# Plain float32 operands in three layers of a graph network, and four transposes of a tile in one run

## The chip, the cores and the metric

The kernel runs on the 8 cores of one Trainium2 chip. Each core computes one of the 8 graphs of the batch, by itself, with the same program. The time is the device time of the slowest core in microseconds. A core has TensorE (PE; its weight loads stand as PEld), VectorE (DVE), ScalarE (ACT), GpSimd (POOL), the queues that issue DMAs (SP's among them), SBUF of 128 partitions, and PSUM of eight banks of 512 float32 columns into which TensorE writes.

## What is computed

Four layers over a graph of N = 2048 nodes with D = 64 features and a 2048 x 2048 adjacency matrix; after each, `x = layernorm(x + layer(x, adj))`.

```python
# layer 0 (NODES)
Wh = h @ W;  e = leaky_relu((Wh@a[:64])[:,:,None] + (Wh@a[64:])[:,None,:], 0.2)
h = elu(softmax(where(adj > 0, e, -9e15), -1) @ Wh + h @ W_res);  layernorm, gamma, beta
# layer 1 (LINE): softmax over the columns
s = x @ W1 + b1;  l = leaky_relu((s@a1+ba1)[:,None,:] + (s@a2+ba2)[:,:,None], 0.01)
ret = elu(softmax(where(adj > 0, l, -9e15), axis=1) @ s)
# layer 2 (ATTEND): 4 heads
scores = leaky_relu(q @ k.T / 8, 0.2) - 1e10 * (1 - adj)
out = leaky_relu(mean_heads(softmax(scores, -1) @ v), 0.2)
# layer 3 (COSINE)
cos = beta * (x @ x.T) / (norm_i * norm_j + bias) - 1e9 * (1 - adj)
out = softmax(cos, axis=1) @ x
```

## The kernel before

Everything stays on the core: the mask in SBUF as one byte an entry, the nodes as 16 tiles of 128 rows, in G = 4 groups of four. The order of the instructions of each engine is written out by hand, and semaphores tie the engines together. An engine takes its instructions in that order.

**Row layers** (`rows_tensor`, `rows_scalar`, `rows_vector`: NODES with 16 steps, ATTEND with 4 heads x 16 = 64). A step n handles one tile of 128 rows against all 2048 columns. In ATTEND its scores are 8 matmuls of 512 columns (L820, L821), since each operand is a pair of float32r numbers: `feat_high` and `feat_low`, with the high part in the upper and the low part in the lower 64 partitions of the stationary side. They write banks 0 to 3. VectorE adds the mask and finds the row minimum (L1021, two halves), ScalarE bends (L920) and takes the exponential (L935), TensorE transposes the 16 blocks of 128 columns (L840, four chunks of four, one bank each), VectorE and ScalarE copy the chunks to `turned` (L1032; in ATTEND chunk 0 by ScalarE, L943), and TensorE multiplies two tiles at a time with the nodes (L857, half of the blocks in each step) and, after 4 or 8 tiles, with the weights (`fold`, L870). ScalarE copies each product (L953). Scores run three steps ahead. In ATTEND the transposes, queries and folds take turns in three banks (4, 5, 6), in NODES in five. Each step in which n % 4 is 3, up to n = 47, also makes a quarter of the next head's query (L830, L831), which ScalarE copies (L962) and VectorE splits (L452). In a step ScalarE first copies the last step's query, then takes the exponential of the next tile, then copies a product (in even steps), then chunk 0, then bends.

TensorE's order in a step is this:

```python
transposes(n, range(0, r.chunks - 1))
scores(n + AHEAD[layer])
transposes(n, range(r.chunks - 1, r.chunks))
next_query(n)
```

followed by the fold, if one is due, and the product. Before each chunk `await_bank` waits for the copy that frees its bank.

**Column layers** (`columns_tensor`, `columns_scalar`, `columns_vector`: LINE and COSINE, 16 steps). TensorE turns the mask by fp8 matmuls with an identity (L1167); in COSINE it first puts the scaled products of the features there (L1163, per half tile 4 float32r matmuls of 512 columns). VectorE combines (L1279, L1297) and finds the extremum, ScalarE takes the exponential (L1221), and TensorE multiplies with normalized values (L1179, float32, the two halves of its columns holding one product each). In COSINE ScalarE makes most reciprocals as a logarithm and an exponential (L1214, L1217), VectorE the others (L1313).

**Between layers**, `pass_on` interleaves finishing steps of a layer with `prepare_*` of the next, group by group: TensorE turns the group's nodes (f = 0, L337), ScalarE copies the high part (L374) and VectorE makes the low part (L394) (f = 1), TensorE multiplies with `wide`, a weight column repeated over the array (f = 2, L360, L361), ScalarE copies that to a row over all partitions (f = 3, L384), VectorE takes its multiple (f = 4, L404). In COSINE ScalarE also makes a scaled copy (L373), VectorE its low part (L391), and f = 2, 3 are the norms (L351, L378). `own_tensor` (L428, L429) multiplies a group's features with `own_w`, for the bias per row and the values, which `own_vector` (L442 to L448) takes over. `prepared` (L456) makes an engine wait for all of it at the start of a layer. For NODES x lands already turned, in a slot of `probs_t`.

Of the kernel before, what the change touches and what calls it, by code (L numbers as in the profile page):

```python
# [5 lines left out]
F32 = mybir.dt.float32  # L6
F32R = mybir.dt.float32r
# [8 lines left out]
P = 128  # L16
# [31 lines left out]
def build(nc, x, x_turned, adj, kept, upper_weights, upper_biases, lower_weights, out):  # L48
# [14 lines left out]
    with ctx:  # L63
# [20 lines left out]

        feat_high = sb("feat_high", [P, N], F32R)
        feat_low = sb("feat_low", [P, N], F32R)

# [29 lines left out]
        wide = [sb(f"wide{layer}", [P, P], F32R) for layer in range(2)]  # L117
        own_w = [sb("own_w0", [P, D + 2], F32R), sb("own_w1", [P, D + 2], F32R), sb("own_w2", [P, HEADS], F32R)]
        mix_w = sb("mix_w", [P, HEADS, P], F32R)
        query_bias = sb("query_bias", [P, HEADS])  # L120
# [12 lines left out]
        held = tmp_b[:, :, :].rearrange("p t d -> p (t d)")  # L133
# [7 lines left out]
        x_rows = probs_t[:, 2, 0:N]  # L141
# [22 lines left out]
        low_rows = slice(D, P)  # L164
        wide_made = [bank(6)[:, 0:P], bank(7)[:, 0:P]]
# [7 lines left out]
        halved = sem("halved")  # L173
        low_made = sem("low_made")
# [39 lines left out]
        def begin_scalar(act):  # L214
# [3 lines left out]
            act.activation(wide[0][:], wide_made[0], ACT.Copy).then_inc(halved, 1)  # L218
# [7 lines left out]
            act.activation(wide[1][:], wide_made[1], ACT.Copy).then_inc(halved, 1)  # L226

            act.wait_ge(evened, 1)
            act.activation(own_w[0][:], w0_sb[:, D:2 * D + 2], ACT.Copy).then_inc(halved, 1)
            act.activation(own_w[1][:], w1_sb[:, 0:D + 2], ACT.Copy).then_inc(halved, 1)  # L230
            act.activation(line_bias[:, 2:3], line_bias[:, 1:2], ACT.Copy, scale=-SHRINK)

        def begin_vector(dve):
# [10 lines left out]
            for layer in range(2):  # L244
                dve.wait_ge(halved, layer + 1)
                dve.tensor_tensor(wide[layer][low_rows], wide_made[layer][low_rows],
                                  wide[layer][low_rows].bitcast(F32), ALU.subtract).then_inc(low_made, 1)
            dve.wait_ge(halved, 4)
            for layer, src in enumerate((w0_sb[low_rows, D:2 * D + 2], w1_sb[low_rows, 0:D + 2])):
                dve.tensor_tensor(own_w[layer][low_rows], src, own_w[layer][low_rows].bitcast(F32),  # L250
                                  ALU.subtract).then_inc(low_made, 1)
# [1208 lines left out]
```

## Time and profile before

| | |
|---|---|
| time, median of 3 runs | 713.11 us (711.38 to 713.86) |
| the profiled execution | 713.39 us |
| its span, slowest core (2) | 711.6 us (cores 704.4 to 711.6) |
| TensorE busy | 642.3 us (90%), 4556 matmuls |
| VectorE busy | 565.5 us (79%) |
| ScalarE busy | 577.8 us (81%) |
| mean granted TensorE clock, core 2 | 0.965 |

The profile is one execution on one core. Busy time is time in which an engine works on some instruction; matmuls overlap in flight. A row of the timeline is one instruction or a run of equal ones: start, duration from the first start to the last end, engine, line, operation, output <- inputs, shape and count, and in brackets how long the engine sat idle before it and which engine's work ended that.

### The profile page before, as it was taken

How to read it: one execution, taken by the hardware profiler on the slowest of the kernel's cores; microseconds unless marked ns; L12 is line 12 of the kernel's file. 1: busy time of each engine (PE TensorE's matmuls, PEld its weight loads, DVE VectorE, ACT ScalarE, POOL GpSimd, SP SyncE). 2: the span in 40 equal slices, each digit the busy share in tenths (PEclk: the TensorE clock that was granted, in tenths of full speed). 3: DMA queues.
4: the chain of work that ended last, by engine and by line, in shares of the span. 5: the costliest groups of instructions: out<-in, count | busy, mean ns of one | idle time of the engine just before them, and what ended most of it. 6: DMA issues, size and time to landing. Idle time of an engine off the chain costs nothing.

```text
span 711.6 us, 11536 instructions; the slowest of 8 cores (704.4 to 711.6 us)
## 1 busy us (share of the span) xinstructions
PE 642.3 (90%) x4556; PEld 461.9 (65%) x4556; DVE 565.5 (79%) x1015; ACT 577.8 (81%) x627; POOL 15.9 (2%) x29
## 2 busy tenths in 40 slices
PE   3788787878879999999999999999999997889995
PEld 2766565734358777777777777777777775645542
DVE  2797896689778887888788877887878886599994
ACT  3899984599759987887887878878878883899993
POOL 5100000000000000000000000000000001000000
PEclk9999998589999999999999999999999999789998
DMA  9995000000000000000000000000000000000001
GB/s 168 90 83 43 1 2 0 1 1 1 1 1 0 1 1 1 1 1 1 2 0 2 1 1 1 1 1 1 2 1 1 1 1 1 1 1 0 1 1 29
DMA packets 5141, 8.05 MB, mean 11 GB/s; under 512 B 2464, under 2 KB 2464, under 8 KB 4960
## 3 DMA queue, kind: packets, MB, share of 16 engines
q0 software_dynamic: 2304, 4.20, 7.4%
q1 hardware_dynamic: 2640, 2.66, 1.4%
q8 instruction: 36, 0.59, 0.4%
q10 hardware_dynamic: 144, 0.46, 0.2%
q14 instruction: 17, 0.14, 0.1%
HBM read 19.38 MB, written 0.52 MB: 28 GB/s over the span
## 4 chain that ended last, share of the span: by engine, by line
PE 56%; ACT 8%; DVE 7%; issue 2%; DVEq 0%
PE ps L857 17%; PE ps L840 17%; PE ps L820 8%; PE ps L821 8%; ACT probs L1214 3%; ACT probs L1217 2%; ACT probs_t L1221 2%; PE ps L870 2%; PE ps L1179 2%; DVE folded_in L1313 1%; DVE probs_t L1297 1%; DVE mixed L1313 1%; PE ps L337 1%; DVE probs L1021 1%; DVE feat_low L394 0%
## 5 line engine op out<-in xcount | busy, mean ns | idle before, releaser
L1032 DVE COPY turned<-ps 128x512 f32<-128x512 f32 x224 | 147.2, 687 | 60.4 <-PE ps L840 59.5
L857 PE MATMUL ps<-turned,node_bufs 128*64 128x256 f32 x1280 | 155.4, 385 | 6.2 <-ACT folded_in L953 6.2
L857 PEld LDWEIGHTS ps<-turned,node_bufs 128*64 128x64 f32 x1280 | 86.5, 136 | 54.6 <-issue 18.3
L820 PE MATMUL ps<-feat_high,query 128*128 128x512 f32 x256 | 107.0, 418 | 0.9 <-DVE query L452 0.3
L821 PE MATMUL ps<-feat_low,query 128*128 128x512 f32 x256 | 101.2, 395 | 0.0
L943 ACT ACTIVATE turned<-ps 128x512 f32<-128x512 f32 x96 | 56.0, 606 | 43.6 <-PE ps L840 43.6
L840 PE MATMUL ps<-ident,probs_t 128*128 128x128 f32 x688 | 90.1, 276 | 1.4 <-ACT probs_t L935 1.3
L840 PEld LDWEIGHTS ps<-ident,probs_t 128*128 128x128 f32 x688 | 76.4, 141 | 21.5 <-issue 8.8
L935 ACT ACTIVATE probs_t<-probs_t 128x2048 f32<-128x2048 f32 x43 | 86.4, 2010 | 0.9
L840 PE MATMUL ps<-ident,probs 128*128 128x128 f32 x592 | 79.9, 282 | 6.7 <-ACT probs L935 5.6
L840 PEld LDWEIGHTS ps<-ident,probs 128*128 128x128 f32 x592 | 67.8, 144 | 23.9 <-issue 10.4
L935 ACT ACTIVATE probs<-probs 128x2048 f32<-128x2048 f32 x37 | 74.3, 2008 | 0.7
L920 ACT ACTIVATE probs_t<-probs_t,head_bias 128x2049 f32<-128x2049 f32 x36 | 72.3, 2007 | 0.0
L920 ACT ACTIVATE probs<-probs,head_bias 128x2049 f32<-128x2049 f32 x28 | 56.2, 2006 | 3.9 <-DVE head_bias L437 3.9
L1179 PE MATMUL ps<-probs_t,v_norm 128*64 128x512 f32 x192 | 50.8, 657 | 7.7 <-DVE v_norm L1256 7.7
L820 PEld LDWEIGHTS ps<-feat_high,query 128*128 128x128 f32 x256 | 48.8, 190 | 11.0 <-DVE query L452 0.8
L821 PEld LDWEIGHTS ps<-feat_low,query 128*128 128x128 f32 x256 | 48.9, 191 | 8.2
L1221 ACT ACTIVATE probs_t<-probs_t,lowest 128x2048 f32<-128x2048 f32 x24 | 47.8, 1992 | 5.2 <-DVE lowest L1279 3.2
L1021 DVE CUSTOM_DVE_ANT_0 probs_t<-ps,mask 128x1024 f32<-128x1024 f32 x36 | 44.1, 1224 | 6.7 <-PE ps L821 6.6
L1021 DVE CUSTOM_DVE_ANT_0 probs_t<-ps,mask,lowest 128x1024 f32<-128x1024 f32 x36 | 45.9, 1275 | 0.0
L1021 DVE CUSTOM_DVE_ANT_0 probs<-ps,mask 128x1024 f32<-128x1024 f32 x28 | 34.3, 1224 | 5.0 <-PE ps L821 4.8
L1021 DVE CUSTOM_DVE_ANT_0 probs<-ps,mask,lowest 128x1024 f32<-128x1024 f32 x28 | 35.7, 1276 | 0.4
(182 smaller groups left out, 919.8 us busy)
## 6 DMA issues: line engine op xcount, KB each, us to landing
mask<-in_adj POOLq DMA_DIRECT2D x16, 256.0 KB, 34.3
probs_t<-in_x_turned SPq DMA_DIRECT2D x1, 1024.0 KB, 12.3
node_bufs<-in_x SPq DMA_DIRECT2D x1, 512.0 KB, 16.9
out<-tmp_a SPq DMA_DIRECT2D x4, 128.0 KB, 2.0
kept_sb<-in_kept ACTq DMA_DIRECT2D x1, 454.0 KB, 4.3
tmp_a<-in_upper SPq DMA_DIRECT2D x1, 256.0 KB, 16.4
tmp_b<-in_lower SPq DMA_DIRECT2D x1, 161.0 KB, 5.0
tmp_b<-in_biases SPq DMA_DIRECT2D x1, 130.0 KB, 19.8
```

What stands on the lines that cost most here:

```text
L820: pe.matmul(ps[:, cols], own, feat_high[:, cols], start=True, stop=False)
L821: mm = pe.matmul(ps[:, cols], own, feat_low[:, cols], start=False, stop=True)
L840: mm = pe.transpose(at[:, u * P:(u + 1) * P], r.slot(n)[:, j * P:(j + 1) * P], ident[:])
L857: mm = pe.matmul(ps[half:half + D, O0:O0 + 2 * P], nodes[layer][:, j, :], turned[:, p % 2, j, :], start=(j < 2), stop=(j >= T - 2))
L920: act.activation(both, both, ACT.Prelu, bias=head_bias[:, n % T, r.head(n):r.head(n) + 1], alpha=1.0 / GAT_SLOPE).then_inc(s.leaky, 1)
L935: act.activation(r.slot(n), r.slot(n), ACT.Exp, scale=-1.0, bias=r.lowest_of(n), accum_out=denom[:, t:t + 1]).then_inc(s.probs, 1)
L943: act.activation(turned[:, p % 2, c * GROUP:(c + 1) * GROUP, n % 2 * P:(n % 2 + 1) * P], bank(r.at["turn", n, c]).rearrange("p (a b) -> p ...
L1021: dve.tensor_tensor_reduce(r.slot(n)[:, cols], ps[:, S0 + hf * HALF:S0 + (hf + 1) * HALF], mask[:, t, cols], GROW * GAT_SLOPE, first, ALU. ...
L1032: dve.tensor_copy(turned[:, p % 2, c * GROUP:(c + 1) * GROUP, n % 2 * P:(n % 2 + 1) * P], bank(r.at["turn", n, c]).rearrange("p (a b) -> p ...
L1179: mm = pe.matmul(ps[up * D:(up + 1) * D, C0 + half * BANK:C0 + (half + 1) * BANK], v_norm[:, n % GROUP, :], by_parity[:, half, up], start= ...
L1214: act.activation(recip(n)[:, cols], norm_cols[:, cols], ACT.Ln, bias=cos_cols[:, 1:2], scale=norms[:, n:n + 1]).then_inc(c_ln, 1)
L1221: act.activation(col_slot(layer, n), col_slot(layer, n), ACT.Exp, bias=lowest[:, n % 2, 2:3] if cosine else lowest[:, n % 2, 1:2], scale=1 ...
```

## The change

TensorE's matmul in plain float32 on 64 partitions takes the place of the float32r pair on 128 in NODES, LINE and COSINE. `feats`, a new float32 tile, holds the turned features in both halves of the partitions (x lands there). The products with `wide`, with `own_w` (now the weights themselves) and the cosine scores use one half of the rows each, which `row_half` picks by bank. The splits into high and low, and the waits for them, go; in COSINE VectorE copies the features after ScalarE has scaled them. In LINE the two halves of a group's row product go to the first halves of banks 4 and 5, which all groups share. ATTEND keeps its pairs. `prepared` falls apart into `held` (features) and `widened` (rows). And in `rows_tensor` all four chunks of transposes come before scores, query and fold. The core of the diff:

```diff
+        feats = sb("feats", [P, N])
-        wide = [sb(f"wide{layer}", [P, P], F32R) for layer in range(2)]
-        own_w = [sb("own_w0", [P, D + 2], F32R), sb("own_w1", [P, D + 2], F32R), sb("own_w2", [P, HEADS], F32R)]
+        wide = [sb(f"wide{layer}", [P, P]) for layer in range(2)]
+        own_w = [w0_sb[:, D:2 * D + 2], w1_sb[:, 0:D + 2]]
-        scaled = query[:, 0, :]
+        scaled = probs[:, 2, 0:N]
+        def row_half(b):
+            return slice(b % 2 * D, (b % 2 + 1) * D)
-            sp.dma_start(x_rows, x_turned).then_inc(turned_x_landed, 16)
+            sp.dma_start(feats[:], x_turned).then_inc(turned_x_landed, 16)
+        line_wide = ps[:, 4 * BANK:6 * BANK].rearrange("p (b c) -> p b c", b=2)[:, :, 0:BANK // 2]
...
         def prepare_tensor(pe, layer, g, f):
-                if g >= 2 and layer == LINE:
-                    pe.wait_ge(prep_wide[layer], g - 1)
+                if g > 0 and layer == LINE:
+                    pe.wait_ge(prep_wide[layer], g)
...
-                pe.matmul(over, weights, feat_high[:, group_cols(g)], start=True, stop=False)
-                pe.matmul(over, weights, feat_low[:, group_cols(g)], start=False, stop=True).then_inc(prep_prods[layer], 1)
+                if layer == NODES:
+                    half = row_half(g)
+                    pe.matmul(wide_bank(layer, g), wide[layer][half], feats[half, group_cols(g)], start=True,
+                              stop=True).then_inc(prep_prods[layer], 1)
+                    return
+                pe.wait_ge(prep_held[layer], g + 1)
+                if layer == LINE:
+                    for b in range(2):
+                        at = g * BANK + b * BANK // 2
+                        mm = pe.matmul(line_wide[:, b, :], wide[layer][row_half(b)], feats[row_half(b), at:at + BANK // 2],
+                                       start=True, stop=True)
...
         def prepare_scalar(act, layer, g, f):
+            if f == 1 and layer != NODES:
+                act.wait_ge(prep_feats[layer], g + 1)
+                if layer == COSINE:
+                    act.activation(scaled[:, group_cols(g)], features(layer, g), ACT.Identity,
+                                   scale=beta_scale[:]).then_inc(prep_scaled, 1)
+                else:
+                    held_in = feat_high if layer == ATTEND else feats
+                    act.activation(held_in[:, group_cols(g)], features(layer, g), ACT.Copy).then_inc(prep_held[layer], 1)
...
         def prepare_vector(dve, layer, g, f):
+            if f == 1 and layer == COSINE:
+                dve.wait_ge(prep_scaled, g + 1)
+                dve.tensor_copy(feats[:, group_cols(g)], features(layer, g)).then_inc(prep_held[layer], 1)
...
         def own_tensor(pe, layer, g):
+                half = row_half(own_bank_at(layer, g))
+                for t in range(g * GROUP, (g + 1) * GROUP):
+                    mm = pe.matmul(own_place(layer, t), feats[half, t * P:(t + 1) * P], own_w[layer][half],
+                                   start=True, stop=True)
...
         def rows_tensor(pe, layer):
-                transposes(n, range(0, r.chunks - 1))
+                transposes(n, range(0, r.chunks))
                 scores(n + AHEAD[layer])
-                transposes(n, range(r.chunks - 1, r.chunks))
                 next_query(n)
...
         def columns_tensor(pe, layer):
                     for up in range(2):
                         cols = slice(hf * HALF + up * BANK, hf * HALF + (up + 1) * BANK)
-                        for first, feats in ((True, feat_high), (False, feat_low)):
-                            pe.matmul(ps[:, at + up * BANK:at + (up + 1) * BANK], scaled[:, n * P:(n + 1) * P],
-                                      feats[:, cols], start=first, stop=False, skip_group_check=True)
+                        half = row_half(up)
+                        pe.matmul(ps[:, at + up * BANK:at + (up + 1) * BANK], scaled[half, n * P:(n + 1) * P],
+                                  feats[half, cols], start=True, stop=False, skip_group_check=True)
...
-            prepared(pe, layer)
+            held(pe, layer)
+            if cosine:
+                widened(pe, layer)
```

## Rows read from the trace of the kernel before

**Rows 1.** Busy time by stage: stretch, its length, PE, PEld, DVE, ACT, POOL, clock, DMA.
```profile
21.20:109.00 87.80, 71.37 (x557) 56.05 (x556) 75.05 (x122) 84.41 (x107) 0.13 (x1) 1.00 0.48 40
...
220.50:587.80 367.30, 366.93 (x2617) 280.94 (x2617) 297.51 (x486) 304.43 (x300) 2.05 (x2) 1.00 0.00 1
...
609.90:703.30 93.40, 86.03 (x512) 46.29 (x512) 80.47 (x157) 85.98 (x65) 0.00 (x0) 0.92 0.00 1
```
**Rows 2.** Timeline of an ordinary step of ATTEND (step 15).
```profile
306.20 1.53 PE L840 MATMUL ps<-ident,probs 128*128 128x128 f32 x12
306.89 0.60 ACT L943 ACTIVATE turned<-ps 128x512 f32<-128x512 f32 x1 [0.98 <-PE ps L840]
```
**Rows 3.** Timeline of the query in step 15 and of step 16 behind it.
```profile
310.08 0.40 PE L831 MATMUL ps<-feat_low,mix_w 128*128 128x512 f32 x1
...
310.41 1.95 PE L857 MATMUL ps<-turned,node_bufs 128*64 128x256 f32 x16
310.52 0.69 ACT L962 ACTIVATE query<-ps,query_bias 128x512 fp32r<-128x512 f32 x1 [1.12 <-PE ps L831]
...
312.29 1.53 PE L840 MATMUL ps<-ident,probs 128*128 128x128 f32 x12
...
313.36 0.59 ACT L943 ACTIVATE turned<-ps 128x512 f32<-128x512 f32 x1
```
**Rows 4.** Sixteen transposes in one run: in NODES, and in step 61 of ATTEND.
```profile
64.28 1.97 PE L840 MATMUL ps<-ident,probs 128*128 128x128 f32 x16
```
```profile
579.12 2.00 PE L840 MATMUL ps<-ident,probs_t 128*128 128x128 f32 x16
```
**Rows 5.** Waits from 237 to 579 us: total, times, longest.
```profile
DVE turned L1032 <- PE ps L840: 51.5, 56, 1.1
...
ACT query L962 <- PE ps L831: 13.3, 12, 1.1
```
**Rows 6.** Timeline of ATTEND's opening: chunk 0 of step 2, and step 3.
```profile
231.97 0.58 ACT L943 ACTIVATE turned<-ps 128x512 f32<-128x512 f32 x1
...
235.65 1.53 PE L840 MATMUL ps<-ident,probs_t 128*128 128x128 f32 x12
```
**Rows 7.** Timeline of the entry of NODES.
```profile
13.73 2.19 ACT L374 ACTIVATE feat_high<-probs_t 128x512 fp32r<-128x512 f32 x4 [4.36 <-DMA probs_t<-in_x_turned]
14.39 2.50 DVE L394 TENSOR_TENSOR feat_low<-probs_t,feat_high 128x512 fp32r<-128x512 f32 x4 [3.80 <-ACT feat_high L374]
...
15.18 0.77 PE L360 MATMUL ps<-feat_high,wide 128*128 128x512 f32 x1 [6.52 <-ACT feat_high L374]
...
20.62 0.16 DVE L442 TENSOR_SCALAR row_bias<-ps 128x4 f32<-128x4 f32 x1 [3.73 <-PE ps L429]
...
21.23 5.79 ACT L927 ACTIVATE probs<-probs_t,row_bias 128x2048 f32<-128x2048 f32 x3 [1.66 <-DVE mixed L443]
```
**Rows 8.** Timeline of the entry of LINE.
```profile
130.77 0.47 PE L360 MATMUL ps<-feat_high,wide 128*128 128x512 f32 x1 [0.38 <-DVE feat_low L394]
...
132.80 1.82 PE L1167 MATMUL ps<-ident_b,mask 128*128 128x128 fp8e5 x16 [1.33 <-DVE turned L404]
...
138.01 0.22 DVE L445 TENSOR_SCALAR row_bias<-ps,line_bias 128x4 f32<-128x4 f32 x1 [0.78 <-PE ps L429]
...
139.93 2.00 ACT L1221 ACTIVATE probs_t<-probs_t,lowest 128x2048 f32<-128x2048 f32 x1 [3.20 <-DVE lowest L1279]
```
**Rows 9.** Timeline of the entry of COSINE.
```profile
601.80 0.76 DVE L391 SCALAR_TENSOR_TENSOR query<-ps,beta_scale,query 64x512 fp32r<-64x512 f32 x1 [0.65 <-ACT feat_high L374]
...
604.71 0.42 DVE L494 TENSOR_TENSOR node_bufs<-tmp_a,root 128x256 f32<-128x256 f32 x1
...
607.20 0.69 ACT L373 ACTIVATE query<-ps,beta_scale 128x512 fp32r<-128x512 f32 x1 [1.41 <-PE ps L337]
...
609.92 2.10 ACT L1214 ACTIVATE probs<-turned,kept_sb,norms 128x2048 f32<-128x2048 f32 x1 [1.06 <-DVE feat_low L394]
```
**Rows 10.** Timeline of one tile of COSINE on TensorE.
```profile
641.26 0.50 PE L1163 MATMUL ps<-feat_high,query 128*128 128x512 f32 x1
...
644.29 1.95 PE L1179 MATMUL ps<-probs_t,v_norm 128*64 128x512 f32 x8
...
646.16 0.50 PE L1163 MATMUL ps<-feat_high,query 128*128 128x512 f32 x1
```

More of the change, by code:

```diff
@@ L333, in prepare_tensor @@
                     pe.wait_ge(row_sems[NODES].added, len(row_of[NODES].groups))
[L334 removed]
+                turned_feats = features(layer, g)
                 for t in range(GROUP):
                     for hf in range(2):
[L337 removed]
+                        mm = pe.matmul(turned_feats[hf * D:(hf + 1) * D, t * P:(t + 1) * P], nodes[layer][:, g * GROUP + t, :],
                                        ident[:], start=True, stop=True)
@@ L408, in build, with own_bank_at @@
         OWN_WIDTH = {NODES: D + 2, LINE: D + 2, ATTEND: HEADS}
+        def own_bank_at(layer, g):
+            return (0, 1, 6, 7)[g] if layer == NODES else 6 + g % 2
         def own_bank(layer, g):
-            return bank((0, 1, 6, 7)[g] if layer == NODES else 6 + g % 2)
+            return bank(own_bank_at(layer, g))
         def own_place(layer, t):
@@ L418, in own_tensor @@
         def own_tensor(pe, layer, g):
-            if layer == NODES and g == 0:
-                pe.wait_ge(low_made, 3)
-            pe.wait_ge(prep_high[layer], g + 1)
-            pe.wait_ge(prep_low[layer], g + 1)
-            if g >= 2 and layer != NODES:
-                pe.wait_ge(prep_own[layer], g - 1)
-            for t in range(g * GROUP, (g + 1) * GROUP):
-                cols = slice(t * P, (t + 1) * P)
-                pe.matmul(own_place(layer, t), feat_high[:, cols], own_w[layer][:], start=True, stop=False)
-                mm = pe.matmul(own_place(layer, t), feat_low[:, cols], own_w[layer][:], start=False, stop=True)
+            if layer == NODES:
+                if g == 0:
+                    pe.wait_ge(evened, 1)
+                elif g == 2:
+                    pe.wait_ge(wide_copied, 2)
+            else:
+                pe.wait_ge(prep_held[layer], g + 1)
+                if g >= 2:
+                    pe.wait_ge(prep_own[layer], g - 1)
+            if layer == ATTEND:
+                pe.wait_ge(prep_low, g + 1)
+                for t in range(g * GROUP, (g + 1) * GROUP):
+                    cols = slice(t * P, (t + 1) * P)
+                    pe.matmul(own_place(layer, t), feat_high[:, cols], head_w[:], start=True, stop=False)
+                    mm = pe.matmul(own_place(layer, t), feat_low[:, cols], head_w[:], start=False, stop=True)
+            else:
+                half = row_half(own_bank_at(layer, g))
+                for t in range(g * GROUP, (g + 1) * GROUP):
+                    mm = pe.matmul(own_place(layer, t), feats[half, t * P:(t + 1) * P], own_w[layer][half],
+                                   start=True, stop=True)
             mm.then_inc(own_made[layer], 1)
@@ L454, in split_query, with held, widened @@
                                             query[low_rows, slot, group_cols(g)].bitcast(F32), ALU.add, ALU.subtract)
-        def prepared(eng, layer):
-            for s in (prep_low, prep_wide) if layer == NODES else (prep_low, prep_wide, prep_rest):
-                eng.wait_ge(s[layer], G)
+        def held(eng, layer):
+            eng.wait_ge(prep_held[layer], G)
+            if layer == COSINE:
+                eng.wait_ge(prep_scaled, G)
+        def widened(eng, layer):
+            eng.wait_ge(prep_wide[layer], G)
         def rows_of(v):
```

127 lines of the change are left out of this document (57 added, 70 removed).

## The prediction, made blind

> **What bounds the kernel now.** I read the busy shares by stage first [rows 1]. Four stages follow each other, and their limits differ. From 21.2 to 109.0 us (the first layer) ScalarE is busy 84.4 of 87.8 us and TensorE only 71.4: ScalarE sets the pace. From 220.5 to 587.8 us (the attention layer, 64 steps) TensorE is busy 366.9 of 367.3 us: it never waits, so whatever it is made to wait for there is added to the end in full. From 609.9 to 703.3 us (the cosine layer) ScalarE is busy 86.0 of 93.4 us; TensorE's 86.0 includes overlap of matmuls in flight and some waits for VectorE, and it works ahead. Between the stages are short chains from engine to engine, in which every operation counts. So the change must be priced in two currencies: in the attention layer by TensorE's waits, elsewhere by the length of the entry chain. The profiled execution took 713.39 us (711.6 of it the span of core 2, 1.8 around it), 0.28 above the median of 713.11.
>
> **Part 1: four transposes in a run, attention layer.** The number of TensorE instructions in a step does not change, only their order: before 12 transposes, 8 score matmuls, 4 transposes, (query, fold), product; after 16, 8, (query, fold), product. Does a change of order save switching? The last query matmul starts 0.33 before the product behind it [rows 3], about 0.1 over the 0.21 that 512 columns take at 2.4 GHz. A float32r matmul in front of the product thus costs one switch, as the transposes in front of it must now, since they too go from the full array to its column halves. So no switch is saved: 0 (at most the 0.1 of one a step).
>
> What is new is a wait. The transposes have three banks, so chunk 3 takes the bank of chunk 0 of the same step, which ScalarE must have copied out. In the old order 8 score matmuls (1.9 us) lay in between; now nothing does. When is the 13th transpose due? Twelve take 1.53 us with the last one's own 0.27 [rows 2]; at a pitch of 0.11 the 13th would start 1.53 - 0.27 + 0.11 = 1.37 after the first.
> - *Ordinary step.* The copy runs from 306.89 to 307.49, 1.29 after the first transpose [rows 2]. That is in time by 0.08, and what the handover costs is seen in the last three steps, which have no scores left and so have all 16 transposes in a run already: 2.00 us, where the first layer with five banks takes 1.97 [rows 4]. Cost 0.03. So the 13th starts about 0.11 after the copy ends.
> - *Step after a query.* ScalarE waits for the query matmul and copies it at 310.52, then has an exponential of 2.0 us and a product copy, and only then copies chunk 0: 313.36 to 313.95, 1.66 after the step's first transpose at 312.29 [rows 3]. The 13th would start at 1.66 + 0.11 = 1.77 instead of 1.37: 0.40 lost. The chain hangs on the query matmul, whose place before the next step doesn't move, so the loss repeats: 12 times, the count of ScalarE's waits for it [rows 5]. 12 x 0.40 = 4.8.
> - *The first three steps.* There ScalarE still lags. In step 2 its copy ends at 232.55 and TensorE's next step starts at 235.65 [rows 6]. Now what follows the copy is transposes 0.44, scores 1.85, product 1.98 and a switch: 232.66 + 0.44 + 1.85 + 0.1 + 1.88 = 236.9 and, as the scores come late too and hold ScalarE's next bend by 0.3, 237.25. Loss 1.6.
> - Steps 3 to 60 less the 12 are 46 ordinary ones: 46 x 0.03 = 1.4. Steps 61 to 63 don't change.
>
> Sum 1.6 + 4.8 + 1.4 = **+7.8 us**. Who else waits: the scores come 0.44 later, and VectorE's masks and the copy of chunk 3 with them. VectorE waited 51.5 us in 56 times for the transposes, 0.9 a step [rows 5], so it keeps some 0.5: cost 0. If that cover were gone, 0.44 a step would show. Bounds: 4 us (the late steps at half, the beginning free) to 10 (0.06 for the ordinary step, 0.5 for the late ones).
>
> **Part 2: plain float32.** A float32r pair (high and low part) is two matmuls of one pass; a float32 matmul over half the rows is two passes, each taking twice as long per column. Their price hangs on whether the two row halves run beside each other. No row of before shows row halves. The nearest is halves of columns in float32: 4 products of 512 columns, recorded as 8, take 1.95 us [rows 10], that is pairs at 0.43 a pass; one behind the other they would take 8 x 0.43 = 3.4. I take the value of the pairs, since the operands are split in the same manner and go to different banks, and keep the other end as a rival. The Trainium skill, page "TensorE: Matmul & The Clock Gate", section "Part 3: Packing small matmuls — row/col tiling", says that matmuls in different row groups run concurrently, which would be this value.
>
> *First layer's entry.* Now: data at 13.7, ScalarE's high part, VectorE's low part, first matmul at 15.18, row bias on VectorE at 20.62, bend at 21.23 [rows 7]. After: first matmul at 13.8; four of 512 columns in pairs at the slow clock (1.2 GHz) are 2 x 2 x 0.86 = 3.4 us, as the eight before; then eight passes for the first group as before. All starts 1.4 earlier, and a stage bound by ScalarE follows, so -1.4. VectorE's first mask step behind the row bias shows no wait for a transfer, so I take the masks to have landed. In one row half only, the eight passes have no partner: same pitch as now, 0.
>
> *Second layer's entry.* VectorE's low part (2.50 for four, so 0.63 to 0.7 each [rows 7]) drops out between copy and matmul; but TensorE is busy in between with the first layer's transitions (turning the last groups' nodes), and the row products now share one pair of banks, so I count 0.55 for the start of the bend. The last row product starts at 130.77; the mask matmuls behind it no longer wait for VectorE's row factor: they start at about 130.9 instead of 132.80 [rows 8], and the own products behind them end before VectorE asks. Its wait of 0.78 before the row bias at 138.01 goes [rows 8]. Together -1.3, seen at ScalarE's first exponential, now 139.93.
>
> *Attention layer's entry* keeps its float32r and its chain: 0.
>
> *Cosine layer's entry.* VectorE's queue holds two pairs of split operations, from 601.80 on (0.76 and 0.69 each), ahead of the last group's normalization, which so starts at 604.71 and is not kept waiting for its root [rows 9]. In their place stand two copies of 0.69, the second after ScalarE's scaling at 602.3: normalization at 603.05, -1.7. At the end of the chain, from ScalarE's scaling at 607.20 to its first logarithm at 609.92, the high part (0.59), its partner on VectorE and the wait for that drop out; the norm copy (0.60) stays: -1.1 of the 2.7. Together -2.8. ScalarE bounds what follows.
>
> *Cosine loop.* Per half tile 4 float32r matmuls take 4 x 0.23; after, 2 pairs at 0.43: the same. The tile has three more changes between row halves and full rows, at about 0.1. One TensorE tile takes 646.16 - 641.26 = 4.90 [rows 10]; 5.1 after. ScalarE has 86.0 / 16 = 5.4 a tile [rows 1]: hidden, 0. Without that cover it costs 16 x 0.2 = 3. The Trainium skill, page "TensorEngine Tiling (Array Packing)", section "Key Properties", says that a change of tiling mode drains TensorE; the tenth above is what rows show for it.
>
> **Sum.** +7.8 - 1.4 - 1.3 - 2.8 = +2.3 us. From the profiled 713.39 that gives 715.7, from the median **715.4**.
>
> **Rivals.**
> - *The wait is mostly slack (not slower).* ScalarE's lateness after a query is 0.37 us of work order; if the later scores and masks let it run its queue sooner, and the opening steps re-form without loss, the 4.8 and the 1.6 fall to about 2, and the entries win: 713.1 + 3.4 - 5.5 = 711.0. It decides at about 5.5 us of waits in the attention layer: below that the kernel gains. Against it: the chain runs from the query matmul, which does not come earlier.
> - *Row halves one behind the other.* Then a cosine tile costs TensorE 4.9 + 1.7 = 6.6 us, over ScalarE's 5.4; 16 tiles and the product tail give about +11, the first entry loses 3.4 and the second 0.4: 715.4 + 15 = 730. It decides from 0.5 us a tile. For it: no row shows row halves; against it: column halves overlap.
> - *Entries win more.* If TensorE's clock falls at other places in the second and the last layer (it is 0.92 in the cosine stage and half for its tail product), 1 to 2 us go either way; this widens the likeliest case.
>
> **How the numbers follow.** The likeliest case, 0.6, lies at 715.4 with its own range 713 to 718. Not slower, at 711 (709.5 to 713): 0.27. Row halves in series, at 730: 0.1. The rest, 0.03, lies below 709.5. The range is 710.0 to 720.0: it takes in the second case with 1 us for the entries below it, and leaves out the third and half of what lies above 718. A measurement of this kernel tells 0.3% (2.1 us) from no change: bounds 711.0 and 715.25. The likeliest case lies on the upper bound, just over half of it beyond: slower 0.4 of the likeliest's 0.6, and the 0.1 of the serial halves, 0.5; faster half of the second case's 0.27 less 0.04 and the 0.03 below, 0.12; within the rest, 0.38.
>
> **What would show it.** In the attention layer: the distance from the first transpose of step 0 to that of step 63 grows from 367.2 to 375 us; TensorE gets a wait for ScalarE's copy of chunk 0, 0.4 us, 12 times; the float32 pairs in the cosine scores start together, and 0.43 apart; the first bend starts at 19.8 instead of 21.2; the first logarithm comes 2.8 earlier in relation to the last fold. Wrong if: the step after a query takes no longer (then part 1 costs 3), a score half tile in the cosine layer takes over 1.3 us, or ScalarE is no longer the busy engine there.

## The result, and the profile after

The kernel after takes 714.96 us (median of 9 runs, 714.52 to 716.17), the one before 712.3 in the same comparison (9 runs, 711.38 to 713.86): 1.0041 times as long, 95% interval 1.003 to 1.0052. The profiled execution took 715.85 us; its slowest core is core 0 with a span of 714.1 (cores 708.2 to 714.1), and what follows is read from it. A few executions of these programs are slower because the cores of one die show a lower granted clock; every ratio below leaves them out, while a median is that of all executions.

The stages of the kernel after, as in [rows 1]: stretch, its length, busy time of PE, PEld, DVE, ACT, POOL, the granted clock, DMA share and GB/s.

```profile
18.40:101.80 83.40, 63.77 (x516) 49.54 (x515) 74.81 (x117) 82.67 (x103) 2.09 (x1) 0.94 0.53 45
217.70:594.30 376.60, 373.03 (x2616) 279.22 (x2616) 292.80 (x486) 304.03 (x300) 2.05 (x2) 0.99 0.00 1
612.40:706.00 93.60, 85.25 (x512) 32.81 (x512) 80.71 (x158) 85.99 (x65) 0.00 (x0) 0.96 0.00 1
```

The attention layer, from the first transpose of its step 0 to that of step 63, has grown from 367.2 to 376.6 us, and TensorE, which had 0.4 us of idle time there, now has 3.6. So only a third of the growth stands in the record as idle time. The rest is in its busy time, which grew by 6.1 us with the same number of matmuls: a wait shorter than the 0.27 us that the last matmul in flight still takes does not show as idle, and in step 0 the clock was low as well (below). The cosine stage is as long as before. The waits of the whole execution (what waited, for which engine's work, total, times, longest) say for what:

```profile
ACT turned L974 <- PE ps L872: 51.7, 52, 2.8
DVE turned L1063 <- PE ps L872: 40.2, 62, 1.9
...
ACT query L993 <- PE ps L863: 14.0, 12, 1.2
...
PEld ps L872 <- ACT turned L974: 6.6, 13, 1.0
...
PE ps L872 <- ACT turned L974: 3.3, 13, 0.7
```

The last two lines are new: the transposes (L872, formerly L840) wait for ScalarE's copy of chunk 0, twice in the opening and behind 11 of the 12 queries. The twelfth is step 16, shown next, where they first wait for VectorE. ScalarE still waits 12 times for the query [rows 5]. The step behind a query, TensorE and ScalarE, answering to [rows 3]:

```profile
311.55 0.40 PE L863 MATMUL ps<-feat_low,mix_w 128*128 128x512 f32 x1
...
311.88 1.95 PE L889 MATMUL ps<-turned,node_bufs 128*64 128x256 f32 x16
311.99 0.69 ACT L993 ACTIVATE query<-ps,query_bias 128x512 fp32r<-128x512 f32 x1 [1.18 <-PE ps L863]
312.57 2.00 ACT L966 ACTIVATE probs_t<-probs_t 128x2048 f32<-128x2048 f32 x1
...
313.76 2.37 PE L872 MATMUL ps<-ident,probs 128*128 128x128 f32 x16
314.12 0.76 DVE L479 SCALAR_TENSOR_TENSOR query<-ps,query_bias,query 64x512 fp32r<-64x512 f32 x1
...
314.82 0.59 ACT L974 ACTIVATE turned<-ps 128x512 f32<-128x512 f32 x1
```

The copy of chunk 0 ends 1.65 us after the first transpose, and the run of 16 takes 2.37 us where an ordinary one takes 2.00 (307.62 to 309.62, one step earlier). The 13th transpose starts 1.71 after the first, in this step and in the 11 others behind a query; 1.37 is the start in an ordinary step. In this one step VectorE's split of the query (L479) is late too: it ends 1.12 after the first transpose, and the ninth, which takes the query's bank, starts at 1.18 instead of 0.93. The copy of chunk 0 is later still, so that costs nothing here. The opening of the layer, answering to [rows 6]:

```profile
217.72 2.26 PE L872 MATMUL ps<-ident,probs 128*128 128x128 f32 x12 [0.32 <-DVE head_bias L464]
220.61 1.12 PE L872 MATMUL ps<-ident,probs 128*128 128x128 f32 x4 [0.63 <-ACT turned L974]
...
228.71 1.82 PE L872 MATMUL ps<-ident,probs 128*128 128x128 f32 x12
231.21 0.66 PE L872 MATMUL ps<-ident,probs 128*128 128x128 f32 x4 [0.68 <-ACT turned L974]
```

There are two waits here, in step 0 and in step 2. In step 0 ScalarE has an exponential (217.98 to 219.98) ahead of the copy. TensorE's clock also differs in step 0: a mean of 0.54 on this core and 0.67 on core 2 before, and 1.00 on core 3 of either kernel.

The three entries, answering to [rows 7], [rows 8] and [rows 9]. First layer:

```profile
13.10 3.79 PE L358 MATMUL ps<-feats,wide 64*128 64x512 f32 x8 [4.55 <-DMA feats<-in_x_turned]
...
16.68 2.54 PE L455 MATMUL ps<-kept_sb,feats 64*128 64x66 f32 x31
...
17.86 0.16 DVE L469 TENSOR_SCALAR row_bias<-ps 128x4 f32<-128x4 f32 x1 [12.04 <-PE ps L455]
...
18.45 2.00 ACT L958 ACTIVATE probs<-probs_t,row_bias 128x2048 f32<-128x2048 f32 x1 [0.44 <-DVE mixed L470]
```

TensorE now starts with the data. From there to the first bend it is 5.35 us; it was 7.50 from the data, 6.05 from the first product. Second layer:

```profile
127.14 0.73 PE L365 MATMUL ps<-feats,wide 64*128 64x256 f32 x4
127.80 1.07 PE L1197 MATMUL ps<-ident_b,mask 128*128 128x128 fp8e5 x16
...
135.46 2.00 ACT L1253 ACTIVATE probs_t<-probs_t,lowest 128x2048 f32<-128x2048 f32 x1 [2.94 <-DVE lowest L1311]
```

The mask matmuls follow the row product at once, where 1.33 us of idle time lay between them. Cosine layer:

```profile
607.91 0.69 DVE L407 COPY feats<-ps 128x512 f32<-128x512 f32 x1 [0.22 <-ACT probs L382]
608.93 0.69 DVE L407 COPY feats<-ps 128x512 f32<-128x512 f32 x1 [0.33 <-ACT probs L382]
609.54 0.42 DVE L526 TENSOR_TENSOR node_bufs<-tmp_a,root 128x256 f32<-128x256 f32 x1
...
611.15 0.69 ACT L382 ACTIVATE probs<-ps,beta_scale 128x512 f32<-128x512 f32 x1 [0.28 <-PE ps L335]
611.74 0.59 ACT L390 ACTIVATE turned<-ps 128x512 f32<-128x512 f32 x1
612.36 2.09 ACT L1246 ACTIVATE probs<-turned,kept_sb,norms 128x2048 f32<-128x2048 f32 x1
```

Two copies instead of four splits stand ahead of the last group's normalization, and scaling, norm copy and first logarithm follow each other on ScalarE without a wait: 1.21 us from scaling to logarithm, where it was 2.72. In the loop, one half tile with and one without the product:

```profile
649.66 1.13 PE L1193 MATMUL ps<-feats,probs 64*128 64x512 f32 x4
...
651.27 1.94 PE L1209 MATMUL ps<-probs_t,v_norm 128*64 128x512 f32 x8
653.14 1.13 PE L1193 MATMUL ps<-feats,probs 64*128 64x512 f32 x4
...
655.59 1.13 PE L1193 MATMUL ps<-feats,probs 64*128 64x512 f32 x4 [0.77 <-DVE lowest L1329]
```

Two matmuls of 512 columns, recorded as four passes, take 1.13 us; a tile is 655.59 - 649.66 - 0.77 = 5.16 us of TensorE (4.90 in [rows 10]).

### The profile page after: what moved, and what is told of

Its sections match the earlier page's. It is cut to its first block, busy times and chain, and to the rows that moved or that the text cites. A ratio compares the mean times of both kernels' runs of the same rounds, so it can differ in the third digit from the quotient of the medians.

```text
span 714.1 us, 11509 instructions; the slowest of 8 cores (708.2 to 714.1 us)
## 1 busy us (share of the span) xinstructions
PE 642.5 (90%) x4564; PEld 440.8 (62%) x4564; DVE 554.1 (78%) x999; ACT 572.5 (80%) x617; POOL 15.9 (2%) x29
## 4 chain that ended last, share of the span: by engine, by line
PE 50%; ACT 13%; DVE 6%; issue 4%; ACTq 0%; DVEq 0%
PE ps L872 15%; PE ps L889 14%; PE ps L852 8%; PE ps L853 8%; ACT probs L1246 3%; ACT probs L1249 2%; ACT probs_t L1253 2%; PE ps L902 2%; PE ps L1209 2%; ACT probs_t L966 1%; ACT probs L966 1%; PE ps L335 1%; ACT turned L974 1%; DVE folded_in L1345 1%; DVE probs_t L1329 1%
## 5 line engine op out<-in xcount | busy, mean ns | idle before, releaser
L1063 DVE COPY turned<-ps 128x512 f32<-128x512 f32 x224 | 147.0, 686 | 40.4 <-PE ps L872 40.2
L872 PE MATMUL ps<-ident,probs 128*128 128x128 f32 x592 | 78.8, 285 | 12.4 <-ACT probs L966 9.3
L872 PE MATMUL ps<-ident,probs_t 128*128 128x128 f32 x688 | 87.1, 278 | 2.6 <-ACT probs_t L966 1.3
L872 PEld LDWEIGHTS ps<-ident,probs_t 128*128 128x128 f32 x688 | 73.8, 141 | 21.4 <-ACT probs_t L966 9.5
L872 PEld LDWEIGHTS ps<-ident,probs 128*128 128x128 f32 x592 | 66.4, 145 | 29.3 <-issue 12.2
L1209 PE MATMUL ps<-probs_t,v_norm 128*64 128x512 f32 x192 | 49.3, 640 | 7.5 <-DVE v_norm L1288 7.5
L1193 PE MATMUL ps<-feats,probs 64*128 64x512 f32 x128 | 36.8, 651 | 6.5 <-DVE lowest L1329 5.5
```

What stands on the lines that cost most here:

```text
L872: mm = pe.transpose(at[:, u * P:(u + 1) * P], r.slot(n)[:, j * P:(j + 1) * P], ident[:])
L1063: dve.tensor_copy(turned[:, p % 2, c * GROUP:(c + 1) * GROUP, n % 2 * P:(n % 2 + 1) * P], bank(r.at["turn", n, c]).rearrange("p (a b) -> p ...
L1193: pe.matmul(ps[:, at + up * BANK:at + (up + 1) * BANK], scaled[half, n * P:(n + 1) * P], feats[half, cols], start=True, stop=False, skip_g ...
L1209: mm = pe.matmul(ps[up * D:(up + 1) * D, C0 + half * BANK:C0 + (half + 1) * BANK], v_norm[:, n % GROUP, :], by_parity[:, half, up], start= ...
```

## The experiments

The comparisons below are by 95% intervals against the kernel before on the same chip (medians 712.07 to 712.37). "Distance" is from the first transpose of step 0 to that of step 63 in the attention layer, the median of a profiled run's eight cores: 367.2 before, 376.0 after.

**The two halves of the change.**

```diff
-                transposes(n, range(0, r.chunks - 1))
+                transposes(n, range(0, r.chunks))
                 scores(n + AHEAD[layer])
-                transposes(n, range(r.chunks - 1, r.chunks))
```

On the kernel before, this alone:

> The kernel before with the new order of the transposes alone. Theory (the order costs what the attention layer shows, the entries are all float32's): from the first transpose of step 0 to that of step 63 of the attention layer about 376 us instead of 367.2, and the rest as before, so 9 us over the kernel before, 721.5. Rival (the float32 part costs something of its own in the attention layer, by its layout or its waits, and the order only 4 to 5): 717 or less, distance 372.

Measured: 722.49 us, ratio 1.0148 (1.0127 to 1.017), distance 375.6 (375.3 to 376.5). The same edit undone in the kernel after:

> The kernel after with the old order of the transposes. Theory: the attention layer's distance is 367.2 again, and the entries keep what they gained (2.1 in the first layer, 1.2 in the second, 3.2 to 4.1 in the cosine layer): 6.5 to 7.4 under the kernel before, about 705.5. Rival (part of those gains is only the clock that comes out of other waits, and goes when the waits go): 3 to 5 under, 708 to 709.

Measured: 707.01 us, ratio 0.9929 (0.9912 to 0.9946), distance 366.8. So the order costs 8.4 to 9.2 us of distance in either format, and the float32 part gains about 5 with the old order (the interval allows 3.8 to 6.3). In time the two do not simply add: the order costs 10.4 on the kernel before and 8.0 on the float32 kernel, so float32 gains 7.5 where the order is the new one. Why these differ by 2.4 was not tried; the intervals are 1.6 to 3.1 us wide. The gain of 5 lies between the two expectations: the theory's 6.5 counts 1.2 for the second layer, and that is what is missing, as shown below. The time lies just outside the rival's 708 to 709 and 1.5 above the theory's 705.5. This kernel is faster than both.

**Where the order costs.** In the kernel after, the old order for some steps only:

```diff
-                transposes(n, range(0, r.chunks))
+                run = not (n < 3 or r.query_at(n - 1) is not None)
+                transposes(n, range(0, r.chunks - 1 + run))
                 scores(n + AHEAD[layer])
+                transposes(n, range(r.chunks - 1 + run, r.chunks))
```

> The kernel after with the old order (scores ahead of the fourth chunk) in the first three attention steps and in the 12 behind a query, and the new one in all others. Theory (the cost of the order is 2.7 in the first three steps, 12 x 0.4 behind a query, and 0.03 in each of the others): the distance falls by 7.5 to about 369, the time to 707.5. Rival (the wait only moves into the following steps, which then show it): 711 or more.

Measured: 707.95 us, ratio 0.9948 (0.9933 to 0.9964), distance 369.4. The theory holds in kind: the distance fell by 6.6, where 7.5 was expected. Worked out from the starts of the transposes, as the sum over the steps of a kind (median of the cores, us; steps 61 and 62 take 8.66 together in every run):

```
                             steps 0-2   12 query   12 behind    34 other
                                         steps      a query      (3 to 60)
before                         15.07     12 x 6.08  12 x 5.62    203.07
after                          17.19     12 x 6.13  12 x 6.03    204.28
old order in 15 steps          14.72     12 x 6.16  12 x 5.65    204.33
query first                    17.42     12 x 6.23  12 x 6.08    204.30
query and split first          17.80     12 x 6.23  12 x 5.65    204.31
```

**Why behind a query.** VectorE copies chunk 0 there:

```diff
-                return (0,) if self.heads else (1, 3)
+                return (1, 3) if not self.heads else (0,) if self.query_at(n - 1) is None else (1,)
```

> The kernel after, but in the 12 attention steps behind a query VectorE copies chunk 0 and ScalarE chunk 1, whose bank is asked for only in the next step. Theory (the 0.40 a step comes from ScalarE's late copy of chunk 0, late by the query's copy ahead of it): the gap between the third and fourth chunk goes from 0.45 to 0.11 in these steps, the distance falls by 12 x 0.4 = 4.8 to 371.8, and the time to about 710.2. Rival (the steps are late by something else, such as a change of mode or the query's own bank, or VectorE becomes the late one): no gain, 714 to 716.

Measured: 713.56 us, ratio 1.0025 (1.0011 to 1.0039), distance 373.7; a step behind a query takes 5.88. Part of the wait went, and part stayed. Step 20 starts at 335.69 here; VectorE:

```profile
334.40 1.27 DVE L1052 CUSTOM_DVE_ANT_0 probs<-ps,mask,lowest 128x1024 f32<-128x1024 f32 x1
...
335.71 0.76 DVE L479 SCALAR_TENSOR_TENSOR query<-ps,query_bias,query 64x512 fp32r<-64x512 f32 x1
336.50 1.45 DVE L1063 COPY turned<-ps 128x512 f32<-128x512 f32 x2
```

VectorE has the second mask half and the query's split ahead of its copy, so its copy of chunk 0 lets the fourth chunk start 0.15 us earlier than ScalarE's did (1.56 after the first instead of 1.71), where 0.34 was there to win (1.37): a new late one in place of the old. The rival, too, was partly right. The cause was then tried from its other end, the query matmul, for which ScalarE waits:

```diff
                 transposes(n, range(0, r.chunks))
+                next_query(n)
                 scores(n + AHEAD[layer])
-                next_query(n)
```

> The kernel after, with the query's two matmuls ahead of the scores instead of behind them. Theory (a step behind a query loses 0.40 because ScalarE, whose queue has the query's copy ahead of the exponential, waits 1.1 us for the query matmul, and so reaches the copy of chunk 0 late): with the query 1.9 us earlier that wait goes, the step takes 5.64 again, the fourth chunk starts 1.37 after the first, and the attention layer's distance falls by 12 x 0.4 = 4.8, time 710.2. Rival (VectorE's split of the query, or the handover of its bank, is the real limit, as in the run where VectorE copied chunk 0): gain 2 or less, 713 to 715.

Measured: 716.70 us, ratio 1.0056 (1.0041 to 1.0072), distance 378.2: 2.2 longer than in the kernel after (the intervals of the two times still overlap). The rival was right on what limits the step, VectorE's split; neither expected a loss. The timeline of core 1 shows why; step 20 starts at 339.15:

```profile
336.00 0.68 ACT L993 ACTIVATE query<-ps,query_bias 128x512 fp32r<-128x512 f32 x1
...
339.15 1.09 PE L872 MATMUL ps<-ident,probs_t 128*128 128x128 f32 x8
...
339.65 0.76 DVE L479 SCALAR_TENSOR_TENSOR query<-ps,query_bias,query 64x512 fp32r<-64x512 f32 x1
339.85 0.60 ACT L974 ACTIVATE turned<-ps 128x512 f32<-128x512 f32 x1 [0.19 <-PE ps L872]
...
340.47 1.10 PE L872 MATMUL ps<-ident,probs_t 128*128 128x128 f32 x8 [0.22 <-DVE query L479]
```

ScalarE's wait for the query is gone and its copy of chunk 0 is in time, ending 1.30 after the first transpose. But in the query's step the scores now come 0.69 us later after its first transpose (2.45 instead of 1.76), VectorE's masks 0.59 later, and behind the second mask half stands the split, which frees the query's bank for chunk 2. It ends 1.26 after the first transpose, where 0.93 is wanted. So there are two conditions. One run moves VectorE's split as well, on top of the last edit:

```diff
-                rest_of_query(n - 1)
...
                 if heads:
+                    rest_of_query(n)
                     add_mask(n + ahead, (1,))
```

> The kernel after with the query's matmuls ahead of the scores, and VectorE's split of the query ahead of the second half of its mask step instead of behind it. Theory (behind a query the run of 16 transposes needs two things in time, ScalarE's copy of chunk 0 by 1.37 and VectorE's split by 0.93 after its start; with the query alone moved the first was in time at 1.29 and the second late at 1.26): now both are in time, the step takes 5.64 to 5.70 again, the distance is 4.5 under that of the kernel after, 371.5, time 710.5. Rival (VectorE is full in these steps, and whatever goes ahead pushes a chunk copy or the second mask half too far): 5.9 or more for the step, 713 or more.

Measured: 712.93 us, ratio 1.0009 (0.9996 to 1.0021), distance 373.4 (372.2 on the cores whose opening is short). The step came out as the theory had it, 5.65, but the time is nearer to the rival's 713 than to 710.5. Step 20, starting at 335.11:

```profile
334.41 0.76 DVE L479 SCALAR_TENSOR_TENSOR query<-ps,query_bias,query 64x512 fp32r<-64x512 f32 x1
...
335.11 2.00 PE L872 MATMUL ps<-ident,probs_t 128*128 128x128 f32 x16
...
335.81 0.60 ACT L974 ACTIVATE turned<-ps 128x512 f32<-128x512 f32 x1 [0.19 <-PE ps L872]
```

The run takes 2.00 us again and the step 5.65: the 12 x 0.4 is shown to be ScalarE's lateness behind the query, with VectorE's split as the next in line. The query step itself grew from 6.13 to 6.23 by the move, 12 x 0.1 = 1.2 us of the missing gain; what these 0.1 us are was not tried. The rest is in the openings, where five of this run's eight cores had the long one and four of eight in the kernel after. With the old order in steps 0 to 2 on top:

```diff
-                transposes(n, range(0, r.chunks))
+                run = not heads or n >= 3
+                transposes(n, range(0, r.chunks - 1 + run))
                 next_query(n)
                 scores(n + AHEAD[layer])
+                transposes(n, range(r.chunks - 1 + run, r.chunks))
```

> As the last one, and the old order in the first three attention steps. Theory (the cost of the run of 16 is the three opening steps, 2.2 to 2.7, the steps behind a query, and 0.03 in each other one): distance 369, time 708, that is the float32 kernel with the old order (707.0) plus 1 to 2. Rival (a run of 16 saves a change of mode once its waits are gone): distance 367 or less, time 706.

Measured: 709.99 us, ratio 0.9968 (0.9957 to 0.998), distance 370.7. That is 1.7 and 2.0 over the theory's 369 and 708, further from the rival's. Even with the large waits gone, this kernel has 3.9 us more distance than the old order (366.8): 34 x 0.035 and 12 x 0.03 in steps without a query, 12 x 0.15 in query steps, of which 0.10 each came with the query's move, and 0.7 in the first three, whose two lengths, 14.4 and 15.1, both kernels show on some cores. No saving of a change of mode shows.

**Row halves.** All plain float32 products in one half:

```diff
         def row_half(b):
-            return slice(b % 2 * D, (b % 2 + 1) * D)
+            return slice(0, D)
```

> The kernel after, with every plain float32 product in the same row half (rows 0 to 63) instead of halves by turns. Theory (row halves run beside each other, so that pairs cost 0.43 a pass of 512 columns and singles double): a half tile's four score passes take 1.72 instead of 0.86, a cosine tile 6.9 us of TensorE against ScalarE's 5.4, the cosine stage grows by 11 to 24, the first bend comes about 3.4 later and the second layer's entry 0.4: 730 to 742. Rival (the halves don't overlap and the equal starts in the records are an artefact of how they are written): same times as the kernel after, 715.

Measured: 756.71 us, ratio 1.0637 (1.061 to 1.0664), above the expected 730 to 742. Core 1 of it, in the cosine loop:

```profile
655.94 1.98 PE L1193 MATMUL ps<-feats,probs 64*128 64x512 f32 x4
...
658.40 1.98 PE L1193 MATMUL ps<-feats,probs 64*128 64x512 f32 x4
...
660.87 1.94 PE L1209 MATMUL ps<-probs_t,v_norm 128*64 128x512 f32 x8
```

The same four passes take 1.98 instead of 1.13 us, 0.85 more: two passes of 0.43. Their single starts say the same. Here they are 655.94, 656.48, 656.90 and 657.33, one behind the other; in the kernel after they are 649.66 and 649.67, then 650.19 and 650.20, two and two. The halves do run beside each other in the kernel after, as the Trainium skill's page "TensorE: Matmul & The Clock Gate", section "Part 3: Packing small matmuls — row/col tiling", has it. From the first logarithm to the end three cores took 117.1 us instead of 101.7, within the expected 11 to 24, and their whole spans were 730.7 to 734.2; the other five took 134.8. On core 0, one of these, the granted clock of two stretches of 14 us early in the loop was this (columns as above):

```profile
635.20:649.20 14.00, 14.00 (x37) 5.80 (x36) 8.30 (x16) 7.27 (x6) 0.00 (x0) 0.50 0.00 0
649.20:663.20 14.00, 14.00 (x45) 5.28 (x44) 8.59 (x15) 8.90 (x8) 0.00 (x0) 0.63 0.00 0
```

Half clock is 1.2 GHz, with TensorE busy all the time. It had been 0.50 from 625.0 on; core 1, with the same program, stood at 1.00 throughout, and its stage is the shorter by 17.7. So the clock, not the passes themselves, puts this kernel above the expected times; why it fell there was not tried. By the means of the cores the first bend came at 20.9 instead of 17.5 (expected 3.4 later), and the second layer's first exponential 3.8 later in relation to the first layer's last tile, where 0.4 was expected. Which of the row and own products of that entry make up the 3.8 was not looked into.

**The cosine layer's entry.** Stage length: from the first transpose of step 63 to the first logarithm, 21.24 to 22.13 on the 16 cores of the two kernels with splits (seven at 21.24 or 21.25, six at 22.13, three between), 18.03 to 18.05 on every core of the kernel after. On the float32 kernel with the old order, VectorE's queue was lengthened again:

```diff
                 dve.wait_ge(prep_scaled, g + 1)
+                dve.tensor_copy(feat_low[:, group_cols(g)], features(layer, g))
                 dve.tensor_copy(feats[:, group_cols(g)], features(layer, g)).then_inc(prep_held[layer], 1)
```

> The float32 kernel with the old order, in which VectorE makes a second, unused copy of 0.7 us of each group's features ahead of the needed one in the cosine layer's entry. Theory (the entry gained 1.7 because VectorE's queue ahead of the last group's normalization got shorter): from the first transpose of attention step 63 to the first logarithm 18.04 becomes 19.2, two copies less the idle time in between. Rival (the normalization was late by its root on ScalarE, or TensorE sets the entry): 18.0.

Measured, one execution: 18.81 to 19.46, median 19.0, near the theory's 19.2 and off the rival's 18.0; 706.79 us. And ScalarE's former copy put back as well:

```diff
                     act.activation(scaled[:, group_cols(g)], features(layer, g), ACT.Identity,
-                                   scale=beta_scale[:]).then_inc(prep_scaled, 1)
+                                   scale=beta_scale[:])
+                    act.activation(feat_high[:, group_cols(g)], features(layer, g), ACT.Copy).then_inc(prep_scaled, 1)
```

> As the last one, and ScalarE also makes the former high part (0.59) between its scaling and the needed norm copy, and VectorE waits for it. Theory (queue lengths alone make the entry): the normalization moves back by 1.7, the end chain grows by 0.5, first logarithm at 20.2 on all cores; on some cores a further 0.9, if the longer wait makes TensorE's clock fall for the last group's turn and norms, as in the kernel before (21.24 and 22.13). Rival (the gain came from the float32 format, not from the missing splits): 18.5 or less.

Measured, one execution: 20.07 or 20.08 on six cores, 20.59 and 20.83 on two; 708.05 us. Core 2:

```profile
601.15 0.69 ACT L382 ACTIVATE probs<-ps,beta_scale 128x512 f32<-128x512 f32 x1 [0.39 <-PE ps L335]
601.73 0.59 ACT L384 ACTIVATE feat_high<-ps 128x512 fp32r<-128x512 f32 x1
602.21 0.60 ACT L391 ACTIVATE turned<-ps 128x512 f32<-128x512 f32 x1
602.84 2.09 ACT L1249 ACTIVATE probs<-turned,kept_sb,norms 128x2048 f32<-128x2048 f32 x1
```

Queue length alone, with the products still in plain float32, gives back 2.04 of the 3.2. The end chain is 1.69, 0.48 more than without the extra copy, as expected. The remaining 1.2 to the kernel before is near the 1.06 that its logarithm waited for VectorE's low part [rows 9], a wait that this run leaves out; no run puts that wait back.

## Why the prediction came true, and where its steps missed

The prediction was 715.4 us, within 710 to 720, and slower by over 0.3% as the likeliest sign, with 0.5; it is 714.96, 0.41% slower. By its own steps:

- **Steps behind a query**, 12 x 0.40: 5.62 became 6.02 to 6.03, twelve times. Right in size and cause; the run with query and split first took it away. The start of the 13th transpose was 1.71, not the predicted 1.77, against 1.37.
- **Ordinary steps**, 46 x 0.03 = 1.4: the 34 others grew by 1.2 together and the 12 query steps by 0.05 each, 1.8 in all. Slightly low.
- **The first three steps**, 1.6: they grew by 2.7 on core 0 (15.1 to 17.8, core 2 before) and by 2.2 on cores with the shorter opening (14.4 to 16.55). This term was mis-sized, and most of it was put in the wrong step: it priced the wait in step 2 alone, at 1.6, and step 2 grew by 0.7 (6.11 to 6.81) on core 0 and 0.3 (6.48 to 6.82) on core 3. Step 0 grew by 2.0 (5.24 to 7.22) and 1.6 (3.64 to 5.23), as ScalarE's exponential stands ahead of its copy of chunk 0 there. With the measured terms the sum of part 1 is 8.8 to 9.3, not 7.8.
- **Switch saving 0**: no run with the new order came below the old one's distance, even without its large waits.
- **VectorE keeps slack**: its waits for the transposes fell from 59.5 to 40.2 us over the whole execution, and the only delay of the transposes that it adds is in step 16, where ScalarE was later still. It did become the late one as soon as the scores moved further, which is the cover the prediction named.
- **First layer's entry**, -1.4: from data to first bend 7.50 became 5.35, 2.1 less. The mis-sized part are the products behind the start, 6.05 to 5.35; the prediction took eight passes "as before", but the own products in pairs are short (31 recorded in 2.54 us). Over all profiled cores the first bend came 1.8 earlier (19.3 on 16 cores, 17.5 on 72, the mean of each).
- **Second layer's entry**, -1.3: the mask matmuls do follow at once. But over the same 16 and 72 cores the first exponential comes only 0.5 earlier (34.47 to 33.96 after the first layer's last tile, standard error 0.3), the loop behind it takes 0.5 longer (50.38 to 50.88, 0.2), and from the first layer's last tile to the attention layer it is 115.4 to 115.2, with a standard error of 0.4. The term was mis-sized at the entry, 0.5 for 1.3, and the step that such a gain reaches the end is not borne out: nothing of it can be told there. In the two kernels' own profiled executions the mean loop is the same, 50.5. Where a gain can go is TensorE's clock in the loop. Among the 72 cores, all with the same program for this layer, the 13 with an entry of 34.95 to 34.99 have a loop of 49.2 (12 of them), the 19 with 33.50 to 33.65 one of 50.5 (all), and the 15 with 33.70 to 33.83 one of 52.1 (14). These two rows are the same last quarter of the loop, on core 0 of the kernel before and core 2 of the one after, whose first exponential came 1.2 earlier and whose loop took 1.6 longer.

```profile
177.30:188.80 11.50, 8.96 (x74) 4.13 (x72) 11.20 (x22) 11.14 (x10) 0.00 (x0) 1.00 0.01 1
```

```profile
174.85:188.00 13.15, 10.55 (x74) 4.42 (x72) 11.24 (x22) 11.17 (x11) 0.00 (x0) 0.87 0.00 1
```

The stretch with the same 74 matmuls takes 1.65 us longer at a mean clock of 0.87. Whether an earlier entry causes the fall or only meets it was not tried. The remaining steps:

- **Attention layer's entry** 0: no change was seen that the scatter of the cores would let one tell.
- **Cosine entry**, -2.8: 3.2 on the cores that stood at 21.24, 4.1 on those at 22.13. The first part was exact (the normalization comes 1.70 earlier, 16.92 to 15.22 after the first transpose of step 63 on core 1). The end chain lost 1.5 instead of 1.1, as norm copy and logarithm now follow without any wait. The further 0.9 was in the cores at 22.13: their last group's transposes took 1.98 us at half clock, and 1.09 after.
- **Cosine loop** 0: 101.7 us from the first logarithm to the end, before and after, on core 0. TensorE's tile 5.16 against the 5.1 predicted, with row halves beside each other. The pairs start together, as said, but 0.53 apart and not 0.43.

Sum with the measured terms: +9.0 - 1.8 - 0.2 - 3.6 = +3.4, measured +2.7 (interval 2.1 to 3.7). That the total was closer than its terms is luck, as they missed both ways: the order cost 1.2 more than predicted, the second entry gave 1.1 less, and the first and the third entry gave 0.4 and 0.8 more.

The rivals: "mostly slack" fell, since the chain from the query repeated in full in all 12 steps. "One behind the other" fell by the run in one row half, which also shows its price as too low: 15.4 in the cosine layer at an even clock, where about 11 was put, and 756.7 in all, where 730 was. "Entries win more" named the right places, as the clock differs from core to core in the second and the last layer; its 1 to 2 us either way can't be told apart in the total.

## What to carry to other kernels

Where a fully busy engine works through few buffers, count for each place in its order what must have been copied out by then, and by which engine; putting work in one run takes away the cover that other work gave, and what it loses is set by the copying engine's worst step, not by its ordinary one. When such a wait is removed, look at once for the second condition behind it: here VectorE's split was in time by 0.15 us only (behind ten of the twelve queries of the kernel after it ends about 0.78 after the first transpose, and 0.93 is wanted; in step 16 it was late already), and two of the three attempts to mend it mostly exchanged one for the other. And of a change with two parts, time each alone: this one holds a gain of 5 us (7.5 beside the new order) and a loss of 8 to 10, and the better kernel (707.0) is the one with half of it.

## What the runs showed of the chip that was not expected

- A gain at a layer's entry need not reach its end: in the second layer the entry is 0.5 us shorter and the loop 0.5 longer, by means over 16 and 72 cores with standard errors of 0.3 and 0.2. One core's last quarter of that loop took 13.15 us at a mean clock of 0.87 and another's 11.50 at 1.00. That the earlier entry causes this is not shown.
- Stage times of equal programs come in a few fixed values that differ by a clock episode: the cosine layer from its first logarithm to the end takes 100.0 or 101.7 us, its entry with splits 21.24 or 22.13, the first three attention steps 14.4 or 15.1, and in the run with one row half the cosine layer 117.1 or 134.8, where the longer value has TensorE at half clock from 625.0 to 649.2 and for most of the 14 us behind it, busy throughout.
- Putting the query's two matmuls between the transposes and the scores, instead of behind the scores, makes a step 0.1 us longer (6.13 to 6.23), with the same instructions.
